# A graph attention layer on eight cores: h copies, early tests and row chains change engines, and TensorE waits for a later piece of x

## The edit

Twelve h copies go from VectorE to ScalarE, which does one early test of both blocks behind each; VectorE copies only the s, d columns and does 24 of the 64 chunk tests of both blocks (DVE_EARLY); all early tests are now of both blocks. The copy of h_own goes to VectorE, and two more groups of products (2 and 7) go to ScalarE. Of the row chains, those of blocks 1, 2 and 3 go to GpSimd but for the reduction and three operations; the first stays on VectorE. VectorE takes 69 of the main steps' tests in place of 15. The last block's first transposes are put among the last matmuls. The second s row is made behind the second trio instead of the fourth, and the third trio waits for the sixth piece of x (X_PIECES index 5) instead of the fifth. Steps of masks and main units are as before: NO_MASK_STEPS differs only from step 35 on, where no masks are left.

```diff
...
-NO_MASK_STEPS = (10, 21, 37)
+NO_MASK_STEPS = (10, 21, 35, 36, 37, 38, 39)
...
 XP = N // NXP
 X_PIECES = ((0, 0, XP // 2), (0, XP // 2, XP)) + tuple((q, 0, XP) for q in range(1, NXP))
-H_DEPTH = 3
-H_GATE = (2, 4)
-S_ROWS_BEHIND = 3
+GATE_TRIO, GATE_PIECE = 2, 5
+S_ROWS_BEHIND = 1
 WARM_BEFORE, WARM_BEHIND = 0, 0
 TRIO = 3
 WIDE = F + 4
 NT = -(-NC // TRIO)
-V_AFTER_PAIR = 11
 OWN_X_AFTER = 20
 
-EARLY_PAIRS = 3
-EXPS_AFTER = 4
-LOG_0_BEHIND = 1
-PRODUCTS_ON_ACT = (3, 4, 5, 6)
-ACT_PRODUCTS_EARLY = ((3, 0), (3, 1), (4, 0), (4, 1), (5, 0))
-ACT_HALVES_AFTER = {16: ((5, 1), (6, 0)), 17: ((6, 1),)}
-UNITS = {3: 2, 4: 4, 5: 5, 6: 6, 7: 8, 8: 10, 9: 10, 10: 10, 11: 11, 12: 12, 13: 13, 14: 13, 15: 15, 16: 16, 17: 17,
-         18: 19, 19: 20, 20: 20, 21: 22, 22: 23, 23: 24}
-DVE_TESTS = {30: 2, 26: 3, 33: 2, 39: 1, 25: 1, 23: 1, 22: 1, 35: 1, 32: 1, 31: 1, 43: 1}
+EARLY_PAIRS = 8
+EXPS_AFTER = 0
+DVE_EARLY = (7, 3, 2, 5, 6, 0, 1, 0)
+HOLD_STATS = ()
+ACT_PER_PAIR, DVE_PER_PAIR = 1, 4
+LOG_0_BEHIND = 2
+PRODUCTS_ON_ACT = (2, 3, 4, 5, 6, 7)
+ACT_PRODUCTS_EARLY = ((2, 0), (2, 1), (3, 0), (3, 1), (4, 0), (4, 1), (5, 0))
+ACT_HALVES_AFTER = {16: ((5, 1),), 17: ((6, 0), (6, 1), (7, 0)), 18: ((7, 1),)}
+UNITS = {3: 1, 4: 2, 5: 3, 6: 4, 7: 4, 8: 5, 9: 5, 10: 6, 11: 8, 12: 9, 13: 10, 14: 10, 15: 11, 16: 13, 17: 14, 18:
+         16, 19: 16, 20: 17, 21: 19, 22: 20}
+DVE_TESTS = {16: 2, 30: 3, 41: 4, 44: 5, 19: 3, 26: 2, 33: 2, 39: 4, 25: 1, 40: 5, 35: 5, 31: 3, 38: 2, 45: 6, 42: 3, 21: 1, 43: 6, 17: 3, 28: 3, 37: 4, 24: 2}
 COPY_ACC_CHUNKS = (1, 5)
 AT_COPY, AT_SCALE, AT_ELU, AT_NORM, AT_OUT = 3, 3, 4, 5, 6
 
@@ -93,13 +94,13 @@
 LAST_MAIN = [max(m for m, unit in enumerate(MAIN_ORDER) if unit[0] == n) for n in range(NB)]
 STAT_ORDER = sorted(range(NM), key=lambda k: (MASK_ORDER[k][0], k))
 LAST_MASK = [STEP_OF_MASK[max(STAT_ORDER[:(n + 1) * NG])] for n in range(NB)]
-COPY_SUMS_AT = [LAST_MASK[n] + late for n, late in enumerate((1, 1, 2, 1))]
-FACTORS_AT = [LAST_MASK[n] + late for n, late in enumerate((1, 1, 2, 2))]
-THRESHOLDS_AT = [LAST_MASK[n] + late for n, late in enumerate((2, 1, 3, 3))]
-ROWS_AT_PE = [LAST_MASK[n] + late for n, late in enumerate((0, 0, 1, 1))]
-ROWS_BEHIND_STATS = (True, True, False, True)
-THRESHOLD_AT_PE = [LAST_MASK[n] + late for n, late in enumerate((3, 1, 3, 3))]
-LOG_AT = [(LAST_MASK[n] + late, c) for n, (late, c) in enumerate(((0, 0), (2, 4), (4, 0), (4, 0)))]
+COPY_SUMS_AT = [LAST_MASK[n] + late for n, late in enumerate((1, 1, 2, 2))]
+FACTORS_AT = [LAST_MASK[n] + late for n, late in enumerate((1, 1, 2, 3))]
+THRESHOLDS_AT = [LAST_MASK[n] + late for n, late in enumerate((2, 2, 2, 8))]
+ROWS_AT_PE = [LAST_MASK[n] + late for n, late in enumerate((1, 0, 1, 1))]
+ROWS_BEHIND_STATS = (False, True, False, True)
+THRESHOLD_AT_PE = [LAST_MASK[n] + late for n, late in enumerate((5, 1, 3, 4))]
+LOG_AT = [(LAST_MASK[n] + late, c) for n, (late, c) in enumerate(((1, 2), (2, 6), (4, 4), (5, 6)))]
...
-ROW_STEPS = 9
+ROW_STEPS = 8
...
+        def parts_of_pair(pair):
+
+            t = 2 * pair + 1
+            bank = pair_banks[pair % len(pair_banks)]
+            parts = [(slice(trio(t - 1)[0], trio(t)[-1] + 1), bank[:, :, 0:TRIO * WIDE])] if t < NT - 1 else [
+                (slice(trio(u)[0], trio(u)[-1] + 1), bank[:, u % 2:u % 2 + 1, 0:len(trio(u)) * WIDE])
+                for u in (t - 1, t)]
+            return [(at, made.rearrange("p b (c w) -> p b c w", w=WIDE)) for at, made in parts]
+
+        def act_chunks(g):
+
+            return range(g * CH + DVE_EARLY[g], (g + 1) * CH)
+
...
@@ -394,9 +421,9 @@
 
             s_rows(0)
             for t in range(NT):
-                wait(pe, h_saved, t // 2 + 1 - H_DEPTH)
-                if t == H_GATE[0]:
-                    pe.wait_ge(xT_loaded[H_GATE[1]], 16)
+                wait(pe, h_saved, t // 2 + 1 - len(pair_banks))
+                if t == GATE_TRIO:
+                    pe.wait_ge(xT_loaded[GATE_PIECE], 16)
...
             def threshold(n):
 
-                pe.wait_ge(dve_step, (n + 1) * ROW_STEPS)
+                pe.wait_ge(arg_ready, n + 1)
                 for t in range(T):
                     last = nc.tensor.transpose(row_ps[n][:, t, :],
-                                               small[:, 11, t:t + 1].to_broadcast([P, P]), id_sb[:])
+                                               small[:, n, 11, t:t + 1].to_broadcast([P, P]), id_sb[:])
                 last.then_inc(thr_ready, 1)
+
+            def to_rows_a(k):
+                pe.wait_ge(acc_copied, 2 * k + 1)
+                for t in range(T):
+                    last = nc.tensor.transpose(trA[:, t * P:(t + 1) * P], accS[0][:, t * P:(t + 1) * P], id_sb[:])
+                last.then_inc(trA_done, 1)
+
+            def to_rows_c(k):
+                pe.wait_ge(acc_copied, 2 * k + 2)
+                for t in range(T):
+                    last = nc.tensor.transpose(trC[:, t * P:(t + 1) * P], accS[1][:, t * P:(t + 1) * P], id_sb[:])
+                last.then_inc(tr_done, 1)
 
             def main(m):
                 n, g = MAIN_ORDER[m]
@@ -453,6 +492,8 @@
                     pe.wait_ge(acc_copied, 2 * (n - 2) + 2)
                 for side, (masks, weights) in enumerate(((T1, WB_parts), (T2, WD_parts))):
                     for c, k in enumerate(chunks_of(g)):
+                        if m == NM - 1 and side == 1 and c == CH - 3:
+                            to_rows_a(NB - 1)
...
@@ -494,8 +524,9 @@
                         sums_to_rows(n)
                 for n in range(NB - 1):
                     if m == LAST_MAIN[n] + AT_COPY - 1:
-                        to_rows(n)
-            to_rows(NB - 1)
+                        to_rows_a(n)
+                        to_rows_c(n)
+            to_rows_c(NB - 1)
 
...
-            def early_uppers(blocks, g):
-
-                for c, k in enumerate(chunks_of(g)):
+            def save_h(pair):
+
+                act.wait_ge(sdz_copied, pair + 1)
+                for at, made in parts_of_pair(pair):
+                    last = nc.scalar.copy(WB[:, at, :].rearrange("p (b c) f -> p b c f", b=made.shape[1]),
+                                          made[:, :, :, 0:F])
+                last.then_inc(h_saved, 1)
+
+            uppers = [((0, 1), k) for g in range(EARLY_PAIRS) for k in act_chunks(g)] + [
+                ((n,), k) for n in (0, 1) for g in range(EARLY_PAIRS, NG) for k in act_chunks(g)]
+            tested_early = [0]
+
+            def early_uppers(count, chunks):
+
+                while count and tested_early[0] < len(uppers) and uppers[tested_early[0]][1] < chunks:
+                    blocks, k = uppers[tested_early[0]]
+                    g, c = divmod(k, CH)
                     act.wait_ge(sdz_copied, pairs_for(k + 1))
                     dst = C[:, blocks[0]:blocks[-1] + 1, g, c * B:(c + 1) * B].bitcast(fp8)
                     last = test(dst, row_of[:, S_AT[blocks[0]]:S_AT[blocks[-1]] + 1, :], k)
-                last.then_inc(upper_made, 1)
+                    if c == CH - 1:
+                        last.then_inc(upper_made, 1)
+                    tested_early[0] += 1
+                    count -= 1
 
...
-            early = [((0, 1), g) for g in range(EARLY_PAIRS)] + [((n,), g) for n in (0, 1) for g in range(EARLY_PAIRS, NG)]
-            for at, (blocks, g) in enumerate(early):
...
-                    act.wait_ge(args_ready, 1)
-                    for k, (dst, arg, scale) in enumerate(((Bt, argB, 1.0), (Dt, argB, SLOPE), (At[:], argA, 1.0),
-                                                           (Ct[:], argC, 1.0))):
-                        last = nc.scalar.activation(dst, arg, ACT.Exp, scale=scale, bias=exp_bias[:, k:k + 1])
-                    last.then_inc(exps_ready, 1)
-                early_uppers(blocks, g)
+            act.wait_ge(row_copied, 1)
+            for pair in range(NT // 2):
+                save_h(pair)
+                early_uppers(ACT_PER_PAIR, 2 * TRIO * (pair + 1))
+            act.wait_ge(s_made, 2)
+            nc.scalar.copy(row_sb[:, 1:3, :], row_of[:, 2:4, :]).then_inc(s_copied, 1)
+            early_uppers(EXPS_AFTER, NC)
+            act.wait_ge(args_ready, 1)
+            for k, (dst, arg, scale) in enumerate(((Bt, argB, 1.0), (Dt, argB, SLOPE), (At[:], argA, 1.0),
+                                                   (Ct[:], argC, 1.0))):
+                last = nc.scalar.activation(dst, arg, ACT.Exp, scale=scale, bias=exp_bias[:, k:k + 1])
+            last.then_inc(exps_ready, 1)
+            early_uppers(len(uppers), NC)
             act.wait_ge(exps_ready, 1)
             act.wait_ge(h_saved, NT // 2)
             for at, (i, part) in enumerate(ACT_PRODUCTS_EARLY):
@@ -615,26 +662,32 @@
             vec.tensor_scalar(W_wide[:, F + 3:WIDE], wa_ps[:, 1:2], BIG, None, ALU.mult)
             vec.tensor_copy(wab, wa_ps[:, 0:1].to_broadcast([P, P])).then_inc(wa_copied, 1)
...
+            def save_sdz(pair):
+
+                dve.wait_ge(sdz_made, 2 * pair + 2)
...
```

(185 more changed lines are left out.)

27 lines of the change are left out of this document (4 added, 23 removed).

## The program it belongs to

```python
h = input @ W
a_src, a_dst = a[:OUT, 0], a[OUT:, 0]
e = leaky_relu((h @ a_src)[:, None] + (h @ a_dst)[None, :], 0.2)
valid = (adj > 0) & (h.sum(axis=1) != 0)[None, :]
att = softmax(where(valid, e, -1e9), axis=1); att = where(valid, att, 0)
L = valid.sum(axis=1); top = att.max(axis=1)
attention = where(att >= 1e-4, att, 0) * L[:, None]
attention = where((top > 1e-4)[:, None], attention, 0)
out = layernorm(x + elu(h + attention @ h))
```

## The kernel as it stood

| what | before |
|---|---|
| time, median of 3 runs | 227.81 us (227.28 to 237.38) |
| the profiled execution's own time, and its span on the slowest core | 225.93 us, 224.1 us |
| busy in the span | PE 169.3, DVE 170.7, ACT 184.3, POOL 20.6 us |
| early tests on ScalarE (L521, C) | 104 calls, 43.4 us; the first 24 are of both blocks at once (128x512), the other 80 of one (128x256) |
| h copies on VectorE (L635) | 12 calls, 10.2 us; 0.95 us for one of 128x768 |
| h_own copy on ScalarE (L585) | 1.06 us |
| products on ScalarE (L573) before 90 us | 62 calls, 21.2 us |
| a product (L699) and a low part (L716) on VectorE | 1.22 us, 1.32 us |
| row chain of block 0 on VectorE | 62.70 to 64.56 us, and 68.49 to 69.03 us |
| DMA | 39.27 MB, 16 engines 99% busy from 22 to 84 us |

### Profiler output for the unedited kernel

How to read it: one execution, slowest core, us unless ns; L and a number is a source line. 1 busy time by engine, 2 the same in 40 slices (tenths; PEclk the granted TensorE clock), 3 DMA queues, 4 the chain that set the end, 5 groups by cost and what they waited for, 6 DMA issues and landing times. The chain is left out here.

```text
span 224.1 us, 4424 instructions; the slowest of 8 cores (221.2 to 224.1 us)
## 1 busy us (share of the span) xinstructions
PE 169.3 (76%) x1702; PEld 136.0 (61%) x1702; DVE 170.7 (76%) x330; ACT 184.3 (82%) x436; POOL 20.6 (9%) x31
## 2 busy tenths in 40 slices
PE   0689921613225379959999999999999999999970
PEld 0479920201102147737888778877888898988850
DVE  0025799899999999799999999999986942456333
ACT  2069969999999999699999999889878998569310
POOL 6000020000000000700000000024002100031001
PEclk9999995555555558988999999999999999999998
DMA  2999999999999999965555572000000000000000
GB/s 54 302 327 328 335 337 338 319 347 342 351 338 333 317 323 318 324 238 189 193 186 187 197 285 85 3 1 3 23 4 0 26 0 0 4 0 25 1 0 23
DMA packets 8628, 39.27 MB, mean 175 GB/s; under 512 B 928, under 2 KB 3360, under 8 KB 4512
## 3 DMA queue, kind: packets, MB, share of 16 engines
q1 hardware_dynamic: 8608, 39.00, 51.8%
HBM read 38.47 MB, written 0.52 MB: 174 GB/s over the span
## 5 line engine op out<-in xcount | busy, mean ns | idle before, releaser
L521 ACT ACTIVATE tested<-banks,sdz 128x256 fp8e4<-128x256 f32 (+1 forms) x241 | 114.9, 709 | 0.0
L457 PE MATMUL banks<-T,WB 128*128 128x256 fp8e4 x512 | 64.5, 282 | 2.9 <-DVE T L690 2.8
L457 PE MATMUL banks<-T,WD 128*128 128x256 fp8e4 x512 | 61.8, 274 | 0.0
L457 PEld LDWEIGHTS banks<-T,WB 128*128 128x128 bf16 x512 | 50.1, 101 | 14.4 <-issue 6.2
L457 PEld LDWEIGHTS banks<-T,WD 128*128 128x128 bf16 x512 | 50.5, 99 | 6.3
L690 DVE SCALAR_TENSOR_TENSOR T<-C,tested 128x512 uint32<-128x512 uint32 x64 | 41.7, 693 | 15.9 <-ACT tested L521 15.7
L521 ACT ACTIVATE C<-banks,sdz 128x256 fp8e4<-128x256 f32 (+1 forms) x104 | 43.4, 730 | 11.1 <-DVE sdz L630 11.1
L422 PE MATMUL banks<-C,WE 128*32 128x256 fp8e5 (+1 forms) x512 | 25.6, 336 | 31.0 <-DVE C L675 21.8
L422 PEld LDWEIGHTS banks<-C,WE 128*32 128x32 bf16 x512 | 12.8, 110 | 41.8 <-DVE C L675 27.2
L642 DVE TENSOR_SCALAR V<-xT_all 128x2048 uint8<-128x2048 int32 x17 | 21.0, 1233 | 0.0
L405 PEld LDWEIGHTS banks<-W_wide,xT_all 128*128 128x128 f32 x128 | 17.5, 218 | 3.1 <-issue 1.8
(11 more groups left out here) (88 smaller groups left out, 101.7 us busy)
## 6 DMA issues: line engine op xcount, KB each, us to landing
xT_all<-adj SPq DMA_DIRECT2D x17, 1024.0 KB, 10.4
adj<-adj SPq DMA_DIRECT2D x15, 1024.0 KB, 12.9
xT_all<-xT SPq DMA_DIRECT2D x7, 512.0 KB, 10.3
xT_all<-xT SPq DMA_DIRECT2D x2, 256.0 KB, 5.7
xN<-x SPq DMA_DIRECT2D x1, 512.0 KB, 13.4
out<-xN SPq DMA_DIRECT2D x4, 128.0 KB, 2.2
E<-WT SPq DMA_DIRECT2D x1, 64.0 KB, 2.0
W_wide<-W SPq DMA_DIRECT2D x1, 64.0 KB, 3.7
```

What stands on the lines that cost most here:

```text
L457: last = nc.tensor.matmul(acc_of(n, side), weights[:, k, :, part], chunk(masks[:, m % RT, :], c).bitcast(fp8), start=(first and c == 0 and ...
L521: return nc.scalar.activation(dst, src, ACT.Relu, scale=BIG, bias=dbig[:, k:k + 1], saturate=False)
```

## Measured

Change in run time: +0.85%.

The changed kernel takes 229.06 us (median of 5 runs), the kernel before 227.81 us (5 runs); the ratio is 1.0085, 95% interval 1.0044 to 1.0126. By that ratio it is 0.85% slower, and its time lies outside the range given. The profiled execution took 229.06 us, with a span of 227.3 us on its slowest core, core 6.

What follows compares the result with a forecast made beforehand. The prediction took VectorE, ScalarE and TensorE as all nearly full once the main steps begin. It left 2.5 us of lead after steps 15 to 30 and 0.6 us from the tail: 3.1 us from 227.8, 224.6 us, range 221.0 to 228.0.

Steps and rivals of the forecast that it cites:

- The step that failed: Prelude: the later gate costs one piece of x, about 1.5 us, but the second s row, 1.57 us, runs inside: even.
- ScalarE and VectorE up to the first cut: Prelude: ScalarE reaches the first threshold test some 2 to 3 us earlier, VectorE the first cut some 2 us earlier.
- the terms I gave for it: ScalarE's prelude: tests 19.8 us less; h copies less h_own add about 8, products 5, a possible wait 2 to 3.
- Steps 15 to 30: Main steps: VectorE even; ScalarE 6.5 us fewer tests but 5 us more products ahead of step 19; 2.5 us lead left.
- the risk I had named: GpSimd's chain of ten small operations delivers a threshold late; TensorE stands 2 to 3 us at some of three blocks: 231 us.
- The 42 tests that move to step 31 and behind: Late main steps: TensorE is the chain from 156.44 us on, so the 42 tests moved there buy nothing.
- The tail: End of the kernel: the A transposes and what reads them leave it, saving some 0.6 us.

## Review

### Why the prediction was wrong

The forecast was 224.6 us, 3.1 us less than the kernel before (227.8 less 3.1 is 224.7; the sum is 0.1 us off); the changed kernel took 229.06 us.

**The main cause** is the wait of the third trio of chunks for the sixth piece of x. With that wait alone put back to the fifth piece, the changed kernel, in the three of eleven executions without a core at a granted clock near 0.80, took 0.9885 (0.9822 to 0.9948) of the time of the kernel before, where as changed it takes 1.0085 (1.0044 to 1.0126); with the later wait alone put into the kernel before, that took 1.0131 (1.0064 to 1.0198). So the wait costs 1.3% in one kernel and an estimated 2.0% in the other, more than the whole measured loss of 0.85%.

**The step that failed** took the later wait as even: one piece of x, 1.5 us, against a second s row of 1.57 us that now runs inside it. Three things were wrong in it.

- Its size, on a core without a lower clock: the third trio starts 2.47 us later on core 1 (15.15 against 12.68 us), and the s row is 1.02 us there. Over the cores it starts at 12.5 to 13.4 us before and at 14.9 to 17.3 us after. The 1.57 us came from core 0 of the trace of before, where the matmuls around that s row also ran at half pace. Left on core 1: +1.30 us at the end of the h pass.
- What follows the idle time. Where TensorE stood 2.6 to 3.9 us ahead of the third trio, its granted clock fell to 0.50 (1.2 GHz) on cores 0, 5, 6 and 7, in or behind the wait; cores 2, 3 and 4, with 0.9 to 1.7 us, kept 1.00, and so did core 1 with 2.60 us, so the length alone doesn't decide it. That such idle time brings the lower clock is also what the Trainium skill says ("TensorE: Matmul & The Clock Gate", What's actually happening): the clock depends on "how busy the PE has been recently". The trace agrees, with those numbers.
- What the clock costs here, for which the forecast had no term. TensorE is busy without a gap in the h pass and so sets its pace: 116 instructions in 13.32 us on core 1, 1.38 us for a pair. At the half clock a pair takes 3.01 us (the kernel before with the later wait, core 2). From the third trio to the reduction core 1 takes 14.63 us and core 6 takes 17.32: 2.7 us for the clock. Core 1:

```profile
15.15 13.32 PE L432 MATMUL banks<-W_wide,xT_all 128*128 128x132 f32 x116 [2.60 <-DMA xT_all<-xT]
```

And the forecast followed one core, while the time is that of the slowest of eight. Each core gets its pieces of x at another moment; with the later wait the h pass ends at 29.5 to 34.6 us, by core, against 28.3 to 31.1 us before. With the earlier wait, the s row ahead of it and at most 1.18 us of idle time, it ends at 27.2 to 28.6 us and the spans are 220.0 to 221.2 us.

**ScalarE and VectorE up to the first cut: the right way, the sizes off.** I had the first cut (where VectorE masks the first unit, ahead of the first main matmul) some 2 us earlier for three units less on VectorE. Counted from the reduction at the end of the h pass, it comes 2.9 us earlier on every core (45.4 to 45.6 us, against 48.3 to 48.4). ScalarE's first threshold test comes 1.7 us earlier (40.7 us behind the reduction on cores 1 and 6, against 42.4 us on cores 0 and 1 before) where I had 2 to 3; the terms I gave for it add up to some 4 us.

**Steps 15 to 30, of which 2.5 us of lead were to be left: wrong, by 2.8 us.** The 2.5 us were a balance of each engine's work and named no wait. The main part, from the first cut to the last main matmul, is 3.20 us longer on core 1, so that of the 2.91 us gained nothing is left. Most is lost by the fifth main step, which starts 27.5 us after the first cut in place of 24.8. Up to there three engines wait for each other, and none of three edits won it back: with the row chains on VectorE the threshold came in time but VectorE's cut didn't (ratio to the kernel before 1.0088, against 1.0085 as changed), with 13 tests more on ScalarE its tests were late (1.0065), and with ScalarE's products moved away it was idle 8.08 us and its tests came late afterwards (1.0394). Part of it is GpSimd's chain, the risk I had named: on core 1 it takes 5.94 us from the reduced sums (90.09 us) to the threshold's arguments (96.03 us), where VectorE took 3.88, a low part of 1.34 us included. For that threshold of block 1 TensorE waits 3.9 us on seven cores and 2.2 us on core 1, against 1.3 to 2.0 us before. The changed kernel, core 1, GpSimd and the waiting transposes, and then the same transposes on core 0, after and before:

```profile
93.99 0.52 POOL L1017 TENSOR_TENSOR small<-small 128x2 f32<-128x2 f32 x1
94.59 0.56 POOL L1019 TENSOR_SCALAR small<-small 128x2 f32<-128x2 f32 x1
95.23 0.19 POOL L1021 TENSOR_TENSOR small<-small 128x2 f32<-128x2 f32 x1
95.51 0.52 POOL L1023 TENSOR_TENSOR small<-sdz,small 128x2 f32<-128x2 f32 x1
...
96.08 0.43 PE L469 MATMUL banks<-id_sb,small 128*128 128x128 f32 x2 [2.22 <-POOL small L1023]
```

```profile
99.90 0.43 PE L469 MATMUL banks<-id_sb,small 128*128 128x128 f32 x2 [3.89 <-POOL small L1023]
```

```profile
97.69 0.43 PE L442 MATMUL banks<-id_sb,small 128*128 128x128 f32 x2 [1.70 <-DVE small L775]
```

But that it costs time was not shown: taking it away brought the fourth main step forward by 2.5 us and the end not at all. A further 1.0 us is lost at step 31, where VectorE has three tests ahead of its cut; fewer tests there took that wait away, and gave nothing at the end. Which mix of the three would keep the 2.9 us gained ahead of the first cut stays open. From the fifth main step to the sixteenth both kernels need 47 us (47.4 before and 47.2 after), with TensorE busy 46.0 and 46.5 of 47 us on core 1: it is the limit there, so the 3.1 us less of ScalarE work in that stretch (42.3 against 45.4 us) bought nothing.

**The 42 tests that move to step 31 and behind: in line with the forecast** that they buy nothing, as from the seventeenth main step on both kernels take nearly the same time on core 1 (59.6 us to the last main matmul, against 59.9 before). **The tail: half.** It is 0.29 us shorter for 0.6 forecast, and the last main part holds the transposes instead (the last main step and they take 3.88 us against 3.66).

Without the later wait the kernel took 222.8 to 225.2 us in three executions, near the 224.6 us forecast. That is luck and no confirmation of the sum: the forecast had its 3.1 us from the steps behind the h pass and the tail, where gain and loss cancel (2.9 us less, 3.1 us more, 0.3 us less), while in the traced execution the h pass gives it all, by the s row ahead of the wait and by no core at the half clock. How much each of these two gives was not measured apart.

### What to carry to other kernels

A wait that is put ahead of the first dense work of an engine should be costed on the slowest core, with the spread of its data's arrival and with the clock behind the idle time, not as the mean time of one more transfer. Filling such a wait with work that is due anyway (here an s row of 1.02 us) left at most 1.18 us of idle time and no core at the half clock; no run moved the s row alone, so what it is worth is not shown. Where three engines feed each other step by step, time taken from one before the loop can come back in the loop, as the 2.9 us did here; count the queue ahead of each hand-over, not busy time.

### What the runs showed of the hardware that was not expected

- TensorE at 0.50 of the clock takes 3.01 us for 12 matmul instructions of 128x132 fp32, and 1.62 us at 1.00. On core 0 of the kernel before, such a group took 3.01 us while the record of the clock says 1.00 from 13 to 17 us, and with the later wait put into that kernel the same is seen on cores 3, 6 and 7 (2.99 to 3.01 us at a recorded 1.00). So the matmuls' own times are to be read beside that record.
- GpSimd operations on two elements a partition take 0.19 us where VectorE stands idle and up to 1.18 us beside it, and the four subtractions from x took 8.89 us in the changed kernel, among VectorE's big operations, and 4.26 us in the kernel before, among mostly small ones. Core 1 of the changed kernel; the second row ends 0.08 us behind the first:

```profile
140.96 1.22 DVE L695 TENSOR_SCALAR V<-xT_all 128x2048 uint8<-128x2048 int32 x1
141.17 1.09 POOL L1008 TENSOR_SCALAR FA<-FA 128x2 f32<-128x2 f32 x1
```

  The Trainium skill has a rule for this ("SBUF — State Buffer", Who interferes with whom): GpSimd and some VectorE instructions share a pair of ports, and whoever is first holds it for its whole instruction. The trace agrees with that: the small operation starts 0.21 us behind the big one and ends with it.
